# Row maxima of attention transposed alone and delivered to the query rows by small DMAs

### Which function is being tuned?

```python
q = split_heads(layernorm(x)) * dh ** -0.5        # x: (32, 256, 256)
k, v = split(ctx, 2, axis=2)                      # ctx: (32, 256, 512)
logits = einsum('bhqd,bhkd->bhqk', q, k) + b + mask(itok)
x = x + einsum('bhqk,bhkd->bhqd', softmax(logits), v)
t = layernorm(x)
shared = (silu(t @ sw1) * (t @ sw2)) @ sw3
w, idx = top_k(softmax(t @ rw + rb), 2)           # two of 8 experts
routed = sum over the two of w * ((silu(t @ ew1[e]) * (t @ ew2[e])) @ ew3[e])
x = x + shared + routed
```

### What was edited?

The query rows become two buffers, and `qm_rows` is gone: only the queries are transposed as a tile. The maxima of a batch are transposed alone, as an array of 128 x n heads, in three portions (heads 0 to 7, 8 to 11, 12 to 15). ScalarE copies the high part of each portion, VectorE subtracts for the low part, and SyncE issues four small DMAs that put both as rows into the query tile. The memset of the two columns is gone. The shared expert's fourth up-projection moves from step 4 to step 5, its first down-projection from step 6 to step 7. Pair 14's count, take, place and exponent move from the last two iterations into iteration 31, and half of batch 28's scatter moves from the expert phase into iteration 32.

```diff
+    M_HEADS = ((0, 8), (8, 12), (12, 16))
+    M_LD = 64
+    LAST_PAIR = sh.B // 2 - 2
-        q_rows = sb("q_rows", [P, PAIRS, S], F32R)
-        qm_rows = sb("qm_rows", [P, PAIRS, S], F32R)
+        q_rows = two("q_rows", [P, PAIRS, S], F32R)
+        m_hi, m_lo = sb("m_hi", [8, S], F32R), sb("m_lo", [8, S], F32R)
...
# SyncE, in its order: after the load of c_in; after the store of out; after the store of xn
+                if cur:
+                    m_load(p, 1, second)
...
+                if cur:
+                    m_load(p, 2, third)
...
+                if nxt:
+                    m_load(1 - p, 0, first)
+                if cur and not nxt:
+                    last_stage(0)
+
+            def m_load(p, k, ready):
+                (a, z), row = M_HEADS[k], (C_MH, C_ML)
+                sp.wait_ge(m_lo_ready, ready)
+                for hh in range(2):
+                    for n, src in enumerate((m_hi, m_lo)):
+                        at = hh * ROWS + row[n]
+                        sp.dma_start(q_rows[p][at:at + 1, a // 2:z // 2, :].rearrange("o a s -> o (a s)").bitcast(F32),
+                                     src[hh:z - a:2, :].bitcast(F32)).then_inc(m_ld, 16)
...
# GpSimd
+                if prev and not cur:
+                    pool.wait_ge(zero_st, 16 * (2 * LAST_PAIR + 2))
+                    rt.scatter(pool, LAST_PAIR, 0, slots_dram[0:sh.SPARE0, :], halves=(0,))
-                    g.memset(q_tok[p][:, :, :, C_MH:C_ML + 1].bitcast(F32), 0.0).then_inc(q_tok_ready, 1)
...
# VectorE: the two small operations of every fourth maximum go, m_rest comes
-                if j == J - 1:
-                    v.tensor_copy(q_tok[p][:, :, heads, C_MH], negm[:, :, heads]).then_inc(m_hi_ready, 1)
-                    v.tensor_tensor(q_tok[p][:, :, heads, C_ML], negm[:, :, heads], ...)
+            def m_rest(b, k):
+                n = M_HEADS[k][1] - M_HEADS[k][0]
+                dve.wait_ge(m_hi_ready, 3 * b + k + 1)
+                v.tensor_tensor(m_lo[0:n, :], tp[0:n, 1, 0:S], m_hi[0:n, :].bitcast(F32), ALU.subtract).then_inc(m_lo_ready, 1)
...
                     maximum(b, p, 7)
+                    m_rest(b, 1)
...
                 gated_unit(2)
+                if cur:
+                    m_rest(b, 2)
...
-                gated_unit(3)
                 if nxt:
                     maximum(b + 1, 1 - p, 3)
...
+                gated_unit(3)
                 if nxt:
+                    m_rest(b + 1, 0)
                     maximum(b + 1, 1 - p, 4)
...
# ScalarE: four copies into qm_rows go, m_first comes (in steps 1, 3 and 6)
-                        a.copy(pairs(qm_rows, n), tp[:, 1, :]).then_inc(qm_rows_ready, 1)
+            def m_first(b, k):
+                n = M_HEADS[k][1] - M_HEADS[k][0]
+                act.wait_ge(m_turned, 3 * b + k + 1)
+                wait_for(act, m_ld, M_LD * (3 * b + k))
+                a.copy(m_hi[0:n, :], tp[0:n, 1, 0:S]).then_inc(m_hi_ready, 1)
...
# TensorE
             def scores_t(b, p, u):
-                pe.wait_ge(qm_rows_ready, QB * b + u // 2 + 1)
+                pe.wait_ge(m_ld, M_LD * (3 * b + max(1, u // 2)))
...
+            def turn_m(b, k):
+                a, z = M_HEADS[k]
+                pe.wait_ge(max_done, 2 * (U * b + z // 2))
+                for j in range(J):
+                    last = t.transpose(tp[0:z - a, 1, j * P:(j + 1) * P], negm[:, j, a:z], ident[:])
+                last.then_inc(m_turned, 1)
...
-                        turn(q_tok[p], 2, 1, m_turned)    # step 1; likewise in steps 3, 5 and 7
+                        turn_m(b, 1)                      # step 1; turn_m(b, 2) in step 3, turn_m(b + 1, 0) in step 6
...
-                step(4, [turns4], up(3))
-                step(5, [turns5])
-                step(6, [turn_xn], down(0) + [router, turns6])
-                step(7, after=[turns7] + down(1))
+                step(4, [turns4])
+                step(5, [turns5], up(3))
+                step(6, [turn_xn], [router, turns6])
+                step(7, after=down(0) + [turns7] + down(1))
...
# the expert phase: GpSimd
-            for row in range(sh.B - 4, sh.B):
+            rt.scatter(pool, PAIR - 1, 0, slots_dram[0:sh.SPARE0, :], halves=(1,))
+            for row in range(sh.B - 3, sh.B):
                 rt.scatter(pool, row // 2, row % 2, slots_dram[0:sh.SPARE0, :])
```

More of the change, by code:

```diff
@@ L272, in load_stage, with scatter, prepare @@
             sp.dma_start(self.stages[:, p, c], rows).then_inc(self.stage_ld[p], 16)
-    def scatter(self, pool, i, p, xn_rows):
+    def scatter(self, pool, i, p, xn_rows, halves=(0, 1)):
+        g, J = self.nc.gpsimd, self.sh.J
+        if 0 in halves:
+            self.prepare(pool, i, p)
+        for c in halves:
+            for j in range(J):
+                g.indirect_dma_start(xn_rows, bass.IndirectOffsetOnAxis(ap=self.idx[p][:, c, j:j + 1], axis=0),
+                                     self.stages[:, p, c, j, :], None).then_inc(self.scattered[p], 16)
+    def prepare(self, pool, i, p):
         g, J = self.nc.gpsimd, self.sh.J
@@ L291, in scatter @@
         hold(pool, self.passed, self.gate_in, 2 * i + p + 1)
[L292 to L295, removed]
 def attention_phase(nc, sh, rt, x, ctx, itok, att_b, rw, rb, out, xn_dram, slots_dram, ident, first_rows, first_w, first_split):
@@ L402, in attention_phase @@
             sem, "k_turned q_turned m_turned o_turned xn_turned".split())
[L403 to L406, removed]
+        m_lo_ready, m_ld = sem("m_lo_ready"), sem("m_ld")
+        k_rows_ready, q_rows_ready, oT_ready, xnT_ready = map(
+            sem, "k_rows_ready q_rows_ready oT_ready xnT_ready".split())
+        s_done, max_done, m_hi_ready, st_done, exp_done, pv_done = map(
+            sem, "s_done max_done m_hi_ready st_done exp_done pv_done".split())
         ve2_ready, rec_ready, att_done, x2_done, xn_done, logit_done, logit_ready = map(
@@ L448, in iteration @@
                 next3, here, before = sp.snap((b + 3) * S), sp.snap(b * S), sp.snap((b - 1) * S)
-                q_used, v_used, k_used = sp.snap(4 * (b + 2)), sp.snap(b + 2), sp.snap(5 * (b + 2))
+                q_used, v_used, k_used = sp.snap(3 * (b + 2)), sp.snap(b + 2), sp.snap(5 * (b + 2))
                 x2_is, xn_is = sp.snap(b), sp.snap(J * b)
+                second, third, first = sp.snap(3 * b + 2), sp.snap(3 * b + 3), sp.snap(3 * b + 4)
                 zero_row, zeros_before = sp.snap(sh.SLOT0 + (b + FIRST_ZEROS) * P * ZT), sp.snap(16 * b)
@@ L485, in iteration, with last_stage @@
                     sp.wait_ge(xn_token, x2_is)
+                if prev:
                     sp.dma_start(rows_of(xn_dram, before), xn[:]).then_inc(xn_st, 16)
+                if nxt:
[10 more added lines that the diff above has]
+                                     src[hh:z - a:2, :].bitcast(F32)).then_inc(m_ld, 16)
+            def last_stage(p):
+                row = 2 * LAST_PAIR + p
+                sp.wait_ge(rt.scattered[p], 16 * 2 * J * LAST_PAIR)
+                sp.wait_ge(xn_st, 16 * (row + 1))
+                rt.load_stage(sp, p, rows_of(xn_dram, row * S))
             sp.dma_start(n_i[:], itok.rearrange("b o -> (b o)").partition_broadcast(P)).then_inc(const_ld, 16)
@@ L564, in iteration @@
                     g.tensor_tensor(rstd2[:], ve2[:], neghalf[:], ALU.pow).then_inc(rstd2_ready, 1)
+                if prev and not cur:
+                    pool.wait_ge(zero_st, 16 * (2 * LAST_PAIR + 2))
+                    rt.scatter(pool, LAST_PAIR, 0, slots_dram[0:sh.SPARE0, :], halves=(0,))
                 if nxt2:
                     pool.wait_ge(qf_ready, J * (b + 3))
-                    hold(pool, passed_pool, m_turned, QB * (b + 1))
-                    g.memset(q_tok[p][:, :, :, C_MH:C_ML + 1].bitcast(F32), 0.0).then_inc(q_tok_ready, 1)
                 split_h(2)
+                if nxt2:
+                    pool.wait_ge(q_tok_ready, 3 * (b + 2) + 2)
+                    g.tensor_tensor(part(q_tok[p], 2), q_heads[p], part(q_tok[p], 0).bitcast(F32), ALU.subtract).then_inc(q_tok_ready, 1)
                 split_h(3)
-                if nxt2:
-                    pool.wait_ge(q_tok_ready, 4 * (b + 2) + 3)
-                    g.tensor_tensor(part(q_tok[p], 2), q_heads[p], part(q_tok[p], 0).bitcast(F32), ALU.subtract).then_inc(q_tok_ready, 1)
                 if feed:
@@ L653, in maximum @@
                 g, j = u // J, u % J
-                heads = slice(R * g, R * g + R)
-                wait_for(dve, m_ready, G * b + g)
+                wait_for(dve, m_turned, 3 * (b - 1) + max(1, g))
                 for a in range(2):
@@ L660, in maximum @@
                                     AX.X, ALU.max, negate=True).then_inc(max_done, 1)
-                if j == J - 1:
-                    dve.wait_ge(max_done, 2 * (U * b + u + 1))
-                    v.tensor_copy(q_tok[p][:, :, heads, C_MH], negm[:, :, heads]).then_inc(m_hi_ready, 1)
-                    dve.wait_ge(m_hi_ready, G * b + g + 1)
```

(94 more changed lines are left out.)

### Where does the old version spend its time?

How to read it: one execution, slowest core, us unless ns; L and a number is a source line. 1 busy time by engine, 2 the same in 40 slices (tenths; PEclk the granted TensorE clock), 3 DMA queues, 4 the chain that set the end, 5 groups by cost and what they waited for, 6 DMA issues and landing times. The chain is left out here.

```text
span 1680.3 us, 40714 instructions
## 1 busy us (share of the span) xinstructions
PE 1568.8 (93%) x12580; PEld 1306.1 (78%) x12580; DVE 1234.8 (73%) x2925; ACT 971.7 (58%) x1814; POOL 903.6 (54%) x1338
## 2 busy tenths in 40 slices
PE   5999999899999999999999867999999999999998
PEld 3677777777777777777777556988888888889997
DVE  6888888888888888888888764556565565656775
ACT  3765555555565556556556624555555555556675
POOL 6445666666576575666666464343443434435444
PEclk9999999999999999999999878999999999999999
DMA  5323323323232242232332447666666656657884
GB/s 214 121 77 97 114 83 125 101 90 130 82 120 99 82 138 88 99 121 82 122 98 82 141 158 200 157 141 142 164 145 153 146 141 166 141 136 184 207 222 97
DMA packets 164489, 218.56 MB, mean 130 GB/s; under 512 B 12492, under 2 KB 123596, under 8 KB 164428
## 3 DMA queue, kind: packets, MB, share of 16 engines
q1 hardware_dynamic: 136684, 181.20, 33.2%
q0 software_dynamic: 27744, 36.59, 13.0%
HBM read 141.09 MB, written 76.66 MB: 130 GB/s over the span
## 5 line engine op out<-in xcount | busy, mean ns | idle before, releaser
L1304 POOL DMA_INDIRECT out_rows<-y_out,idx x150 | 236.0, 1574 | 384.3 <-ACT y_out L1435 334.8
L659 DVE TENSOR_REDUCE negm<-s_ps 128x2 f32<-128x512 f32 x512 | 328.4, 682 | 23.7 <-PE s_ps L910 20.5
L846 ACT ACTIVATE prob<-st_ps 128x512 f32<-128x512 f32 x512 | 279.9, 604 | 38.5 <-PE st_ps L922 31.8
L858 ACT CAST k_rows<-tp 128x512 fp32r<-128x512 f32 x128 | 75.3, 588 | 190.8 <-PE tp L896 190.8
L1499 DVE TENSOR_TENSOR w_lo<-w_raw,w_hi 128x1024 fp32r<-128x1024 f32 x132 | 160.5, 1225 | 29.1 <-ACT w_hi L1424 29.1
L1380 PE MATMUL y<-w_hi,h_hi 128*128 128x256 f32 x600 | 171.4, 286 | 9.3 <-DVE h_lo L1511 9.3
L1380 PE MATMUL y<-w_lo,h_hi 128*128 128x256 f32 x600 | 169.6, 283 | 0.0
L1380 PE MATMUL y<-w_hi,h_lo 128*128 128x256 f32 x600 | 169.6, 283 | 0.0
L951 PE MATMUL ff<-fx_hi,w_hi 128*128 128x256 f32 x448 | 140.2, 313 | 26.6 <-DVE fh L683 26.5
L910 PE MATMUL s_ps<-k_rows,q_rows 64*128 64x256 f32 x1024 | 141.2, 327 | 24.5 <-DVE negm L659 21.5
L294 POOL DMA_INDIRECT slot_rows<-stages,idx_s x128 | 130.9, 1022 | 58.0 <-issue 30.4
(11 more groups left out here) (211 smaller groups left out, 4393.2 us busy)
## 6 DMA issues: line engine op xcount, KB each, us to landing
w_raw<-in_L_ffn_ew SPq DMA_DIRECT2D x129, 512.0 KB, 4.7
slot_rows<-zeros SPq DMA_DIRECT2D x43, 516.0 KB, 9.6
stages<-xn_rows SPq DMA_DIRECT2D x64, 258.0 KB, 5.0
c_in<-in_ctx SPq DMA_DIRECT2D x32, 512.0 KB, 4.3
rows<-slot_rows SPq DMA_DIRECT2D x28, 516.0 KB, 4.3
xn_rows<-xn SPq DMA_DIRECT2D x32, 258.0 KB, 2.5
x_in<-in_x SPq DMA_DIRECT2D x32, 256.0 KB, 4.4
x_res<-in_x SPq DMA_DIRECT2D x32, 256.0 KB, 2.7
```

The source lines that it names most:

```text
L659: v.tensor_reduce(negm[:, j, mine], s_ps[:, a * HALF:(a + 1) * HALF].rearrange("p (h s) -> p h s", h=2), AX.X, ALU.max, negate=True).then_ ...
L846: a.activation(prob[:, s % 4, cols], st_ps[:, cols], ACT.Exp).then_inc(exp_done, 1)
L1304: g.indirect_dma_start(out, bass.IndirectOffsetOnAxis(ap=idx[p][:, c:c + 1], axis=0), y_out[p][:, c, :], None, compute_op=ALU.add).then_in ...
```

### What were the times without the change?

| | |
|---|---|
| median time, 3 runs | 1681.87 us (1680.95 to 1682.06) |
| the profiled execution's own time | 1682.09 us |
| its span in the profile | 1680.3 us |
| busy share of the span | PE 93%, PE weight load 78%, DVE 73%, ACT 58%, POOL 54% |
| busy in the 150 us from 600 to 750 us (attention) | PE 139.00 us, DVE 128.12, ACT 87.23, POOL 99.66 |
| scatter of rows to slots (POOL) | 128 of them, 130.9 us, 1022 ns each |

### Did it help?

The edit hardly moved the run time (-0.37%).

The changed kernel takes 1675.41 us (median of 7 runs, 1673.16 to 1678.47), the kernel before 1681.39 us beside it. The ratio is 0.9963, 95% interval 0.9953 to 0.9974: some 6 us faster, where 27 were forecast. The profiled execution took 1674.56 us, with a span of 1672.7 us. Of that span PE is busy 1552.6 us (1568.8 before), VectorE 1186.6 (1234.8), ScalarE 941.2 (971.7).

What follows compares the result with a forecast made beforehand. TensorE was taken to set the pace in attention's steady state. From 1681.9 us, 22 us (0.7 us a batch over 31 batches) and 5 us at the end were taken off, giving 1655 us, range 1625 to 1679.

Steps and rivals of the forecast that it cites:

- 2.15 - 1.45 leaves 0.7 us a batch, 22 us over 31 batches: Attention: 1.1 us of net TensorE work and 1.05 us of hidden wait saved, less 1.45 us of stall, every batch.
- The removed transposes and the hidden wait: TensorE in attention's steady state: sixteen fewer transposes, six small ones added, net 1.1 us; gated-unit wait hidden, 1.05 us a batch.
- The stall of 1.45 us a batch: Attention's seventh-step scores wait about 1.2 us for the last maxima; the context load costs every other batch perhaps 0.5 us.
- Their way: Last quarter's maxima to the query tile: 0.4 us for the subtract, 1.5 us to issue, 2 us to land.
- those scores come 1.5 us earlier: Attention's seventh step: its scores, starting at 851.86 before the change, start some 1.5 us earlier with the savings.
- The stronger form of it: Small DMAs queue behind large transfers, each batch waits 2.5 us for its maxima, about 1687 us; slower was given 0.09.
- off the path: Attention's steady state: VectorE and ScalarE have slack; VectorE's eight and ScalarE's four dropped operations are not on the critical path.
- The end's bookkeeping and scatter: First routed tile waits 8.5 us behind sixteen serial scatters; two scatters and pair 14's gates leave, saving about 5 us.
- where 1.5 were estimated: SyncE's issue of the last quarter's maxima DMAs: 1.5 us, estimated from the queue's larger transfers.
- the 3.5 us that were estimated: Maxima's DMAs in attention: 1.5 us to issue and 2 us to land, estimated from the queue's larger transfers.

### Why was the prediction right in direction and wrong in size?

**The main cause of the small gain.** The forecast was 1655 us, 27 us less; 1675.4 us was measured, 6 us less. The gains were as large as forecast: 20.2 us in the 22 batches from 6 to 28 and 6.1 us in the scatter at the end. What was missed is a loss of 19.2 us at the two ends of attention, where TensorE waits for the row maxima and its clock falls: 10.2 us before batch 6 and 9.0 us from iteration 30 on. With the maxima left out in batches 0, 1, 30 and 31 the kernel took 1664.1 us. Batch 6 began at 205.3 us instead of 215.3 (205.1 before the change), and iteration 31 with what follows up to the shared rows' load took 27.3 us instead of 31.6 (28.1 before). Iteration 30 did not get shorter in that kernel (27.2 us against 24.9), so the cause of the 4.5 us lost there is read from the trace and not shown.

**The step that failed** is "2.15 - 1.45 leaves 0.7 us a batch, 22 us over 31 batches". That sum set the transposes and the wait that go (2.15 us a batch) against the maxima's DMAs arriving late (1.45 us), and took every batch for one of the steady state. Iterations 0, 1, 30 and 31 have no shared-expert matmuls for TensorE between a portion's maxima and the scores that need it. There it waited 2.22, 1.27 and 1.57 us for the DMAs at the start, and 1.72 and 2.73 us at the end, and further for maxima ahead of the small transposes.

**The clock.** Of the three DMA waits at the start, the first cost nothing: the kernel before waits 2.3 us for exponentials in that place, and the first weighing begins at 39.64 us against 39.65 before. The other two are 2.8 of the 10.2 us. After them the granted clock fell to 0.53, 0.96, 0.72 and 0.60 in the four stretches from 50 to 90 us, where the kernel before has 1.00 in all of them; 0.5 is 1.2 of 2.4 GHz. With the maxima left out it was 1.00 again, and the whole 10 us were back. How the loss at the start splits between waits and clock is read from the trace; no run isolates it. The Trainium skill says in "TensorE: Matmul & The Clock Gate", section "HAM oscillation — how this bites in real kernels", that an unhidden wait for a DMA can put the array back to half clock, so that the work after it runs slowly too. The trace agrees for batch 1: behind a wait of 1.57 us that ended at 75.1 us, sixteen weighing matmuls took 1.94 us instead of 1.07.

The waits are not the whole story of the clock, and what makes it fall in batch 0 stays open. With 84 useless matmuls laid over the waits of batches 0 and 1, the clock still fell to 0.50 at 52 us, after TensorE had been busy 7.6 of 8 us. In batch 1 of that kernel it held at 1.00, and the batch took 26.5 us instead of 29.5, although 42 matmuls had been added to it. With the maxima left out, a wait of 1.19 us up to 50.62 us remained, and the clock stayed at 1.00. In iteration 30 of that last kernel, 24 useless matmuls laid over two waits raised the clock from 0.70 to 0.94 between 912 and 940 us and shortened the iteration from 27.2 to 23.05 us. In the changed kernel itself the clock of iteration 30 is 0.86, against 0.92 before.

**The removed transposes and the hidden wait.** From batch 6 to 28 TensorE's busy time fell by 18.1 us (627.99 to 609.93), 0.8 us a batch where 1.1 was forecast. The up-projections' wait for the gated unit went from 21.0 to 0.3 us in 600 us, as forecast. That took both moves: with the first down-projection back in step 6, 5.6 us of that wait came back and the kernel took 1682.9 us.

**The stall of 1.45 us a batch** did not come in the steady state: TensorE waited 0.5 us for the maxima's DMAs in all of the 600 us. Their way was priced rightly: from the last portion's subtract to its scores 3.9 us were forecast, and in the iteration shown here it is 3.92 us (838.64 to 842.56). The forecast let those scores come 1.5 us earlier; but the fourth up-projection, moved one step later, now stands in front of them and fills the time, and 0.15 us of wait is left:

```profile
838.64 0.40 DVE L700 TENSOR_TENSOR m_lo<-tp,m_hi 4x256 fp32r<-4x256 f32 x1
...
840.91 0.56 SPq L514 DMA_DIRECT2D q_rows<-m_lo  x1
...
842.13 0.28 PE L1010 MATMUL ff<-fx_lo,w_hi 128*128 128x256 f32 x1
842.56 0.50 PE L974 MATMUL st_ps<-q_rows,k_rows 64*128 64x256 f32 x4 [0.15 <-DMA q_rows<-m_lo]
```

The stronger form of it, in which each batch waits 2.5 us because the small DMAs queue behind the large transfers, did not come either. Instead, TensorE's wait for VectorE's maxima grew from 12.5 to 31.2 us in the 600 us, some 0.9 us a batch, so VectorE was not off the path as the forecast had it. The missing stall and the grown wait partly cancel: 0.92 us a batch was measured where 0.7 was forecast, partly by luck. What makes that wait grow is open. With the first down-projection put back, VectorE's wait for the down-projections fell from 28.1 to 7.5 us, but 29.0 us of other waits of VectorE came, and TensorE's wait stayed at 29.6 us.

**The end's bookkeeping and scatter** were forecast at 5 us. The stretch from the expert phase's first load to the first routed rows shortened by 6.1 us, and TensorE's wait for those rows fell from 8.5 to 1.0 us. With this part alone put back the kernel took 1677.8 us, so it is worth about 2.5 us net. That run also clears it of the loss in iteration 30, which was as long without it (24.8 against 24.9 us).

### What carries over to other kernels?

When a change lengthens the way of a value through a software pipeline, look for the iterations that lack the filling work, mostly the first and the last few, and price them by themselves: here the two ends took back 19.2 of 26.3 us. A wait of TensorE is not priced by its own length alone; read the granted clock of the stretch behind it, and see whether the kernel before waits in the same place for something else. Marks that recur once an iteration, set side by side for both kernels, show in one table where a gain was made and where it was given back. A mark on a queue also shows the queue's own delays: the mark of batch 0 came 2.5 us later here, while TensorE was not late.

### What did the runs show of the hardware?

Waits of 1 to 2 us were followed by long stretches at half clock in some places and not in others. In the kernel without maxima in the four batches, two waits of 1.16 and 1.61 us for maxima were followed by a granted clock of 0.50 in each slice from 922 to 936 us, although TensorE was busy through them. In the same kernel a wait of 1.19 us that ended at 50.62 us was followed by 1.00 up to 90 us. In the kernel with useless matmuls at the start the clock fell to 0.50 at 52 us without such a wait, after TensorE had been busy 7.6 of 8 us.

Small DMAs were not cheaper for SyncE than large ones: from 831 to 848 us each of the 2 KB and 4 KB transfers took 0.56 to 0.64 us on its queue, the 512 KB context load 0.37 us. These are the rows of one portion and the load ahead of it, after:

```profile
831.00 0.37 SPq L483 DMA_DIRECT2D c_in<-in_ctx  x1
831.52 0.64 SPq L514 DMA_DIRECT2D q_rows<-m_hi  x1
832.20 0.56 SPq L514 DMA_DIRECT2D q_rows<-m_lo  x1
832.80 0.56 SPq L514 DMA_DIRECT2D q_rows<-m_hi  x1
833.40 0.56 SPq L514 DMA_DIRECT2D q_rows<-m_lo  x1
```

One portion so takes 2.4 us to issue, where 1.5 were estimated. At the start the scores that waited for a portion began at 45.32 us, 1.65 us after the issue of its last DMA began at 43.67 us and 3.49 us after that of the first (41.83), so issue and landing together took the 3.5 us that were estimated.
